# Additions of tile 1 between weight splits, later requests for u, S4D exponentials on ScalarE by head, first loads on two queues

**Profiler page.** The page is one execution under the profiler, slowest core; times in us unless marked ns, Lnnn a source line. Parts: engine busy times, 40 slices in busy tenths (PEclk is TensorE's granted clock), DMA queues, the critical chain, the costliest instruction groups (busy, mean ns, idle before and its releaser), DMA issues.

```text
span 456.3 us, 7725 instructions
## 1 busy us (share of the span) xinstructions
PE 442.6 (97%) x2766; PEld 378.6 (83%) x2766; DVE 277.1 (61%) x519; ACT 179.0 (39%) x325; POOL 120.7 (26%) x171
## 2 busy tenths in 40 slices
PE   8989999999999999999998899999999999999995
PEld 7989899888888888787876688888888878899994
DVE  7953666568766765758722876685655552264455
ACT  1333222756565454344321344444444432232300
POOL 1123322534244200100030773532242001203210
PEclk9999999999999999999998999999999999999999
DMA  7999985546443325876594675451123249978852
GB/s 232 416 379 352 333 310 181 191 133 214 162 165 135 116 69 205 272 267 184 186 314 137 212 256 172 145 184 49 46 94 98 93 148 367 315 251 269 298 193 93
DMA packets 34247, 93.98 MB, mean 206 GB/s; under 512 B 4100, under 2 KB 8484, under 8 KB 33316
## 3 DMA queue, kind: packets, MB, share of 16 engines
q1 hardware_dynamic: 28516, 74.57, 47.1%
q0 software_dynamic: 5120, 17.83, 12.4%
q10 hardware_dynamic: 576, 1.11, 0.6%
HBM read 81.23 MB, written 12.27 MB: 205 GB/s over the span
## 4 chain that ended last, share of the span: by engine, by line
PE 80%; DVE 7%; DMA 7%; issue 2%; POOL 1%; POOLq 1%; SPq 1%; ACT 0%; DVEq 0%
PE bk L1226 16%; PE bk L1228 15%; PE bk L1227 15%; PE bk L1319 8%; PE bk L1320 7%; PE bk L1321 7%; PE bk L1438 5%; PE bk L1156 3%; DMA uy<-ut 2%; DMA toep<-k_dram 1%; DMA mb<-aw_dram 1%; DVE small L718 1%; DVE phase L708 1%; DMA k_dram<-k_sb 1%; DMA stage<-wgu 1%
## 5 line engine op out<-in xcount | busy, mean ns | idle before, releaser
L1226 PE MATMUL bk<-y_hi,w_hi 128*128 128x512 f32 x308 | 120.9, 393 | 1.9 <-issue 1.8
L1228 PE MATMUL bk<-y_hi,w_lo 128*128 128x512 f32 x308 | 119.9, 389 | 0.0
L1227 PE MATMUL bk<-y_lo,w_hi 128*128 128x512 f32 x308 | 119.9, 389 | 0.0
L1319 PE MATMUL bk<-hs_hi,ds 128*128 128x512 f32 (+1 forms) x220 | 77.7, 353 | 0.4 <-DVE hs_lo L571 0.4
L1321 PE MATMUL bk<-hs_hi,ds 128*128 128x512 f32 (+1 forms) x220 | 77.0, 350 | 0.0
L1320 PE MATMUL bk<-hs_lo,ds 128*128 128x512 f32 (+1 forms) x220 | 76.9, 350 | 0.0
L1226 PEld LDWEIGHTS bk<-y_hi,w_hi 128*128 128x128 f32 x308 | 57.8, 188 | 16.1 <-issue 4.4
L1228 PEld LDWEIGHTS bk<-y_hi,w_lo 128*128 128x128 f32 x308 | 57.8, 188 | 12.1
L1227 PEld LDWEIGHTS bk<-y_lo,w_hi 128*128 128x128 f32 x308 | 57.8, 188 | 11.7
L542 DVE TENSOR_TENSOR w_lo<-stage,w_hi 128x512 fp32r<-128x512 f32 (+1 forms) x44 | 28.9, 656 | 48.5 <-ACT w_hi L926 48.4
L1319 PEld LDWEIGHTS bk<-hs_hi,ds 128*128 128x128 f32 x220 | 42.0, 191 | 7.3 <-issue 2.0
(11 more groups left out here) (113 smaller groups left out, 568.8 us busy)
## 6 DMA issues: line engine op xcount, KB each, us to landing
ds<-ds_dram SPq DMA_DIRECT2D x44, 512.0 KB, 4.3
stage<-wgu SPq DMA_DIRECT2D x22, 512.0 KB, 3.5
mb<-aw_dram POOLq DMA_DIRECT2D x40, 272.0 KB, 3.5
toep<-k_dram SPq DMA_DIRECT2D x16, 512.0 KB, 5.4
mby<-aw_dram POOLq DMA_DIRECT2D x24, 272.0 KB, 4.5
we_sb<-we SPq DMA_DIRECT2D x6, 1024.0 KB, 9.4
ds_dram<-wd_pair SPq DMA_DIRECT2D x11, 512.0 KB, 2.9
uy<-ut SPq DMA_DIRECT2D x4, 1024.0 KB, 8.7
```

Of the source, the lines that this page charges most:

```text
L1226: pe.matmul(bank[:, :], w_hi[:, f % 2, w, rows], y_hi[:, y, c, :], start=(start and c == 0), stop=False, skip_group_check=True)
L1227: pe.matmul(bank[:, :], w_hi[:, f % 2, w, rows], y_lo[:, y, c, :], start=False, stop=False, skip_group_check=True)
L1228: last = pe.matmul(bank[:, :], w_lo[:, f % 2, w, rows], y_hi[:, y, c, :], start=False, stop=(c == 1), skip_group_check=True)
L1319: pe.matmul(sums_, w[:, 0, d], hs_hi[s][:, tok], start=start, stop=False, skip_group_check=True)
```

**Timings so far.**

| | before |
|---|---|
| median of the runs | 457.8 us |
| profiled execution | 457.95 us |
| its span | 456.3 us |
| TensorE busy | 442.6 us (97%) |
| VectorE busy | 277.1 us (61%) |
| ScalarE busy | 179.0 us (39%) |
| GpSimd busy | 120.7 us (26%) |
| granted TensorE clock | 0.996 of full |

**Reference program.**

```python
dtA = A * dt[:, None]
P = dtA[:, :, None] * jnp.arange(length)
K = 2.0 * jnp.einsum('hn,hnl->hl', Cs, jnp.exp(P)).real       # S4D kernel of each head
...
x = x + _L0_ffn_ref(_L0_cond_ref(x, ...), W_gate, W_up, W_down)
x = x + _L1_ffn_ref(_L1_cond_ref(x, weight, ids), route_w, A, Bw)
```

**Change tried.** Four things, in one diff. The additions of tile 1 leave the start of the second gate/up stage, and stand after part A and part C of the first weight split, two each. The third and the fourth quarter of u are asked for after the Toeplitz blocks of pairs 7 and 11 in place of 5 and 9. The exponentials of S4D are taken by ScalarE straight from the constants, one instruction of 48 columns for each of 32 heads with the rate as scale, ahead of both sines; GpSimd does no part of S4D any more and VectorE multiplies all of v. The parameters and the first quarter of the first expert's weights are asked for by ScalarE's queue.

```diff
         @block.sync
-            sp.dma_start(par[:, :, :], params).then_inc(par_in, 16)
             sp.dma_start(ra_sb[:, :, :], ra).then_inc(ra_in, 16)
-            for k in range(C):
+            for k in range(1, C):
                 sp.dma_start(we_sb[0][:, :, k * P:(k + 1) * P], we[0][:, :, k * P:(k + 1) * P]).then_inc(we_part[k], 16)
...
-                if pair in (5, 9):
+                if pair in (7, 11):
                     load_u(pair // 4 + 1)
...
-                if d and f == 0:
-                    for c in range(C):
-                        dve_x1(dve, 1, c)
...
             if t == 1:
-                for part in (PART_A, PART_C, PART_B, PART_D):
-                    dve_split_w(dve, 1, 0, part)
+                dve_split_w(dve, 1, 0, PART_A)
+                dve_x1(dve, 1, 0)
+                dve_x1(dve, 1, 1)
+                dve_split_w(dve, 1, 0, PART_C)
+                dve_x1(dve, 1, 2)
+                dve_x1(dve, 1, 3)
+                dve_split_w(dve, 1, 0, PART_B)
+                dve_split_w(dve, 1, 0, PART_D)
...
-            ts(s4d, S(13), al, float(NB), None, ALU.mult)
...
-            dve.wait_ge(exp_done, 1)
+            dve.wait_ge(exp_done, H)
             seen(s4d)
-            dve.tensor_tensor(u_tab[:, :, :], u_tab[:, :, :], tab(expo, 0, NA), ALU.mult).then_inc(u_done, 1)
-            heads = slice(H // 2, H)
-            dve.wait_ge(expo_done, 2)
-            dve.tensor_tensor(v_tab[:, heads, :], tab(phase, 1024, NB)[:, heads, :], tab(expo, 512, NB)[:, heads, :],
-                              ALU.mult).then_inc(v_done, 1)
+            dve.tensor_tensor(u_tab[:, :, :], u_tab[:, :, :], expo[:, :, 0:NA], ALU.mult).then_inc(u_done, 1)
+            dve.tensor_tensor(v_tab[:, :, :], tab(phase, 1024, NB), expo[:, :, NA:NA + NB], ALU.mult).then_inc(v_done, 1)
...
         @block.scalar
+            act.dma_start(par[:, :, :], params).then_inc(par_in, 16)
+            act.dma_start(we_sb[0][:, :, 0:P], we[0][:, :, 0:P]).then_inc(we_part[0], 16)
+
+            def exps(first, end):
+
+                for h in range(first, end):
+                    act.activation(expo[:, h, :], con[:, K_E:K_E + NA + NB], ACT.Exp, scale=small[:, 8, h:h + 1]).then_inc(exp_done, 1)
+
+            act.wait_ge(s4d, s4d_at["exponent"])
+            act.wait_ge(con_in, 16)
+            exps(0, 8)
+            copy_aw(act, 0)
+            exps(8, 24)
+            copy_aw(act, 1)
+            exps(24, H)
             act.wait_ge(s4d, s4d_at["angle"])
             act.activation(small[:, 18:20, :], small[:, 16:18, :], ACT.Sin, scale=TWO_PI).then_inc(sin_done, 1)
             act.activation(small[:, 20, :], small[:, 16, :], ACT.Sin, scale=TWO_PI / 2).then_inc(sin_done, 1)
-
-            copy_aw(act, 0)
-            copy_aw(act, 1)
             act.wait_ge(s4d, s4d_at["turns"])
             act.activation(phase[:, :], phase[:, :], ACT.Sin, scale=TWO_PI).then_inc(sin_done, 1)
             copy_aw(act, 2)
-            act.wait_ge(expo_done, 2)
-            act.activation(expo[:, :], expo[:, :], ACT.Exp).then_inc(exp_done, 1)
...
         @block.gpsimd
-            pool.wait_ge(con_in, 16)
-            pool.wait_ge(s4d, s4d_at["exponent"])
-            pool.tensor_tensor(tab(expo, 0, NA), over(13, NA), index(K_A, NA), ALU.mult).then_inc(expo_done, 1)
-            pool.tensor_tensor(tab(expo, 512, NB), over(8, NB), index(K_B, NB), ALU.mult).then_inc(expo_done, 1)
-            pool.wait_ge(sin_done, 3)
-            pool.wait_ge(exp_done, 1)
-            heads = slice(0, H // 2)
-            pool.tensor_tensor(v_tab[:, heads, :], tab(phase, 1024, NB)[:, heads, :], tab(expo, 512, NB)[:, heads, :],
-                               ALU.mult).then_inc(v_done, 1)
...
-            pe.wait_ge(v_done, 2)
+            pe.wait_ge(v_done, 1)
...
+    consts[:, K_E:K_E + NA] = np.arange(NA) * NB
```

More of the change, by code:

```diff
@@ L36 @@
 Y_FREE = 4
-K_ID, K_A, K_B, K_L, K_SIGN, K_OFF, K_RANK, K_END = 0, 128, 144, 176, 180, 181, 182, 190
+K_ID, K_A, K_E, K_B, K_L, K_SIGN, K_OFF, K_RANK, K_END = 0, 128, 144, 160, 192, 196, 197, 198, 206
 LOG2E = 1.4426950408889634
@@ L158, in build @@
         whole = sb("whole", [P, 2048], F32, r_y + 8192)
-        expo = sb("expo", [P, 1536], F32, r_y + 16384)
+        expo = sb("expo", [P, H, NA + NB], F32, r_y + 16384)
         u_tab = sb("u_tab", [P, H, NA], F32, r_y + 22528)
@@ L203, in build @@
         s_step = sem("s_step")
-        s4d, s4d_em, sin_done, expo_done, exp_done = sem("s4d"), sem("s4d_em"), sem("sin_done"), sem("expo_done"), sem("exp_done")
+        s4d, s4d_em, sin_done, exp_done = sem("s4d"), sem("s4d_em"), sem("sin_done"), sem("exp_done")
         s4d_at = {}
```

**Predicted.** TensorE, busy 97% of the span, was taken to bound the kernel. Gains of 1.2 (v) + 0.6 (u) + 1.8 (additions) + 0.1 (first loads) = 3.7 us gave 454.1 us, range 452.6 to 456.4 us.

**Outcome.** The edit hardly moved the run time (-0.47%).

The kernel took 456.65 us (median of 19 runs, 455.39 to 458.09), beside 458.9 us for the kernel before (19 runs, 455.94 to 462.85). The ratio is 0.9953 with a 95% interval of 0.993 to 0.9976: faster by 2.2 us (1.1 to 3.2 us), where 3.7 us were forecast. The profiled executions have spans of 455.0 and 456.3 us, 1.3 us apart.

What follows compares the result with a forecast made beforehand.

Steps and rivals of the forecast that it cites:

- TensorE bounds the kernel, so only its gaps can be won: Whole span: TensorE is busy 97% of it, so only its few gaps can be won, three of 1.8, 1.2 and 0.7 us.
- TensorE's wait of 1.8 us before the first gate/up product of d = 1: Second gate/up stage: TensorE waits for additions behind the splits; with two run before part C, all 1.8 us go.
- The later requests for u win 0.6 us: Convolution: u's third quarter, asked for two pairs later, no longer holds up the Toeplitz blocks; 0.6 us of a 0.7 us wait.
- S4D without GpSimd: Start of the kernel: v comes 1 to 2 us earlier, so TensorE's wait of 1.2 us for it goes.
- The half that I read from VectorE: VectorE's chain to v: two instructions stretched by GpSimd (1.89 and 1.65 us); about 3 us less, minus about 0.6 us.
- the sum for ScalarE: ScalarE at the start: 32 exponentials, about 7 us from constants near 9 us, copies, one table load; sines near 19 us.
- Nothing more, since TensorE has adapter products until then.: Start of the kernel: earlier v wins only the 1.2 us wait, as adapter products occupy TensorE until then.
- The first loads on two queues win 0.1 us: Start of the kernel: asking for the first loads on two queues may bring 0.1 us.

**Why the prediction was only partly right.**

Forecast were 454.1 us (452.6 to 456.4 us) from 457.8 us, so 3.7 us less. The timed runs gave 456.65 us beside 458.9 us, a ratio of 0.9953 (0.993 to 0.9976), so 2.2 us less: the direction was right, the size was not. The gain comes from the additions of tile 1 and, less of it, from the later requests for u; the rebuilt S4D part, which was to add 1.2 us, added nothing, because ScalarE's exponentials and a second table load held back its sines and with them the table v.

**TensorE bounds the kernel, so only its gaps can be won.** Right in the main. TensorE is busy for 442.1 us after the change and for 442.6 us before, so of the 1.3 us between the two spans 0.8 us lie in its gaps. The other 0.5 us lie in its busy time, which also moves with the granted clock, as the last section shows.

**The main cause of the gain: the additions of tile 1, moved ahead of the later weight splits, take away TensorE's wait of 1.8 us before the first gate/up product of d = 1.** Right in mechanism, and the measured size agrees. The wait was 1.8, 2.1 and 2.2 us in the three traces with the old order and is gone from the five with the new one. With this part alone the kernel took 456.25 us beside 458.13 us, a ratio of 0.9943 (0.9908 to 0.9978): 2.6 us less, 1.0 to 4.2 us.

**The later requests for u win 0.6 us.** Right by the traces. In the kernel after, the request for the third quarter goes out at 49.92 us without holding back a Toeplitz block, and the Toeplitz wait fell from 0.7 to 0.2 us. From the first convolution product to the adapter products behind the convolution it took 39.23 to 39.55 us in the four traces with the earlier requests, and 38.45 to 38.96 us in the four with the later ones. With the additions and u together, and S4D as before, the kernel took 455.66 us beside 458.13 us, a ratio of 0.9919 (0.9888 to 0.9951): 3.7 us less (2.2 to 5.1 us), where I had given 2.4 us to these two. The timed runs do not part this from the additions alone, as the intervals overlap.

**S4D without GpSimd brings v, the table of 32 fine steps that TensorE multiplies by u, 1 to 2 us earlier and wins 1.2 us.** This step failed. After the change the product of u and v started at 27.74 us, and before it at 27.33 us. With S4D and the first loads changed alone the kernel was slower, 460.5 us beside 458.21 us, a ratio of 1.005 (1.0015 to 1.0085). The prize was also smaller than the one trace said: in three more traces with S4D as before, TensorE's wait for v was 0.72 to 0.85 us and not 1.2 us.

The half that I read from VectorE was right. An operation of 32 columns fell from 1.89 to 0.18 us and the last product of u from 1.65 to 0.69 us, and VectorE was ready for the sines near 18.97 us. The Trainium skill, page "GPSIMD Engine Reference", section "1. Specifications", says that GpSimd shares its SBUF interfaces with VectorE, and that VectorE's instructions with two inputs in SBUF contend with it; the trace agrees, as the product of u by the exponentials took 0.96 us more while GpSimd worked.

The half that failed was the sum for ScalarE: "the sines come near 19 us, about when VectorE wants them". They came at 20.44 us, and VectorE stood still for 1.95 us until then. The constants landed at 8.3 us, earlier than the 9 us that I took. But there are two table loads of 1.28 us in the chain and not one, which is the term with the largest error: the kernel before loads its first table at 0.87 us while ScalarE has nothing to do, and here the load comes only when the constants have landed. The exponentials took 7.54 us, 0.236 us each, where I took 0.21 us from an activation of 32 columns. The Trainium skill, page "ScalarE: Activation LUTs", section "What ACT_TABLE_LOAD costs", gives 186 ns plus 0.833 ns for each column, 93 ns more for a scale that is read through a pointer, and 93 ns of overlap between neighbours; the estimate from it for one of 48 columns is 319 ns. The trace agrees: a median of 319 ns.

What shows the cause is a run with the exponentials' time cut: with 16 exponentials of 96 columns in place of 32 of 48, each for two heads with the rate of the first one (every second head's own rate is left out), they took 4.57 us, the sines came at 17.75 us, and the product of u and v started at 25.59 us and not at 27.74 us. So it was the exponentials' time on ScalarE that cost what the rest of this part had won. That kernel took 451.69 us in one run. Of its 5.0 us against the whole change 3.0 us are there by the first gate/up product; about 1.7 us are the granted clock, by the estimate in the last section.

**"Nothing more, since TensorE has adapter products until then."** This failed too. I had taken the adapter products as work that goes on by itself. They need ScalarE to empty their banks, and the third of those copies now stood behind all exponentials, a table load and the sines. TensorE waited 1.7 us for it. In this trace the wait cost nothing by itself, as the adapter products still ended at 27.27 us and v came at 27.59 us. It would have held back the product of u and v had v come early.

**The first loads on two queues win 0.1 us.** Not settled. The adapter products start at 5.19 us in the kernel after and at 5.71 us before, but at 5.29 to 5.35 us in three other traces with the old loads, and what they gain is lost behind the waits above. The parameters landed 1.35 us later, which cost nothing, as VectorE then waited for ScalarE's sines. The constants landed earlier: with the loads back in one queue ScalarE's chain began at 8.72 us and not at 8.32 us, and the product of u and v at 28.16 us and not at 27.74 us. That kernel took 457.05 us in its one run.

What stays open: with S4D and the first loads alone the traces show about 1.1 us of loss by the first gate/up product, and the timed runs 2.3 us (0.7 to 3.9 us). The interval holds both. Of those runs, 7 of 12 had a mean granted clock of 0.993 or less, and 1 of 17 of the kernel before; whether the later start brings that about was not tried. The runs above 0.993 have medians of 458.42 us (5 runs) and 458.16 us (16 runs of the kernel before), so most of the 2.3 us goes with the lower clock. That this part did not bring the 1.2 us is shown; how much it lost, and through what, is not. The wait of TensorE for the gathered adapter weights, which I had left out, was 2.8 us after the change and 2.2 us before; it was between 1.8 and 2.8 us in all traces, and what sets it was not tried either.

**What to carry to other kernels.**

When work moves to an engine that is far from busy on average, lay out its queue for that stretch, in order, and look at what else stands behind it: here it was the sines, on which the next table hung, and the copies that free the banks of the bounding engine. When the bounding engine shows two waits in a row, ask which of them ends last: by the trace, taking away the first alone would have won nothing here. Take a small instruction's price from one with the same operands, and ask of every table load whether it still falls into idle time. A wait between two stages that comes from order alone, like additions behind splits that nobody needs yet, was the part of this change that paid what was counted.

**What was not expected of the hardware.**

TensorE waits once for the gathered adapter weights, and at the end of this wait or just behind it the granted clock fell to half in seven of the eight traces. Windows of the kernel before, whose TensorE stood idle for 2.15 us until 241.21 us (window and its length in us, busy us of TensorE, its weight loads, VectorE, ScalarE and GpSimd, then TensorE's clock, DMA share, GB/s):

```profile
242.00:244.00 2.00, 2.00 (x17) 1.46 (x10) 1.39 (x7) 0.00 (x0) 0.00 (x0) 0.67 0.05 10
244.00:246.00 2.00, 2.00 (x7) 1.52 (x6) 0.08 (x1) 0.00 (x0) 0.00 (x0) 0.50 0.00 0
246.00:248.00 2.00, 2.00 (x10) 1.65 (x9) 0.42 (x1) 0.63 (x1) 0.00 (x0) 0.98 0.18 18
```

and of the run with 16 exponentials in place of 32, whose TensorE stood idle for 2.23 us until 238.61 us:

```profile
238.00:240.00 2.00, 1.39 (x33) 1.15 (x34) 0.17 (x1) 0.00 (x0) 0.00 (x0) 1.00 0.50 199
240.00:242.00 2.00, 2.00 (x10) 1.65 (x9) 1.29 (x6) 0.00 (x0) 0.00 (x0) 1.00 0.00 0
```

In the first the clock goes from 2.4 to 1.2 GHz once TensorE works again, and by these clocks the stretch costs (0.33 + 0.50 + 0.02) x 2 us = 1.7 us, an estimate. In the second, after as long a wait, it stays. The seven waits where it fell were 1.8 to 2.8 us long, so the length of the wait alone does not decide it here. The spread of the runs agrees with this estimate: of the 17 runs of the kernel before that were timed beside S4D and the first loads alone, six had a mean clock of 0.999 or 1.0 and a median of 456.96 us, ten had 0.995 or 0.996 and a median of 458.63 us. A single run, like the 451.69 us of the kernel with 16 exponentials (mean clock 0.999), thus carries some 1.7 us of luck.
